# An audio tower on one core: attention over tokens sorted by bucket, with the hash coefficient applied only inside a query block's own keys

## The chip, the cores and the metric

The kernel runs on one core of a Trainium2 chip. The metric is the time of one execution on the device in microseconds, the median of several runs. The core has five engines that run their own instruction streams and meet at semaphores: TensorE (PE, its weight loads shown as PEld), VectorE (DVE), ScalarE (ACT), GpSimd (POOL) and SyncE (SP, which here only issues DMAs). Matmul results land in PSUM, eight banks of 128 partitions x 512 float32 numbers; everything else lives in SBUF.

## What is computed

Two sequences of 4096 tokens with 256 features pass three stages. The first makes tokens from frames of a waveform (matmul, normalisation, GELU). The second is attention with 16 heads of 16 features; queries serve as keys too, and a hash decides a coefficient. The third is a linear layer with eight routed low-rank experts. The part that matters is the attention:

```python
q = (x @ Wq.T + bq).reshape(B, S, H, Dh)          # B 2, S 4096, H 16, Dh 16
v = (x @ Wv.T + bv).reshape(B, S, H, Dh)
bits = (einsum('bshe,en->bshn', [q, 1], hyperplanes) >= 0)   # 6 bits
buckets = sum(bits * 2 ** arange(6))              # 0..63, per token and head
scores = einsum('bhsd,bhtd->bhst', q, q) / sqrt(256)
same = (bucket of s == bucket of t)
attn = softmax(scores * (62 + same), axis=-1)     # 62, or 63 in the same bucket
out = einsum('bhst,bhtd->bhsd', attn, v)
```

So 32 head problems (2 sequences x 16 heads) of 4096 x 4096 scores each have to be made, scaled by 62 or 63, put through an exponential and multiplied by the values. Nothing in it depends on the order of the tokens of a head.

## The kernel before

Every engine has its own program in the function `audio_tower`; the order of all work is written out by hand, with semaphores between the engines.

Token stage. Sixteen groups of 512 tokens run as a two-stage pipeline (`two_stages`): PE makes the projections, DVE normalises, splits the queries into a high and a low float16 part (`split_queries`, `low_parts`, `near_low_parts`, L924 to L933), adds the bias to the values (`group_values`, L938) and makes the bucket codes (`buckets`); SP stores queries, values, norms and codes to DRAM (`leave`, L364 to L371). Between the token stage and the attention the norms give an upper bound for the scores of each query, which is subtracted before the exponential (L977 to L988).

Attention. Heads go in pairs through a loop of 16 rounds. A head is 32 key tiles x 2 halves of 2048 queries, so a pair is `STEPS` = 128 steps and the loop has 2048 steps. In a step keys lie on the partitions and 2048 queries on the free axis. The first 1792 columns of a half get their coefficient by multiplication, the last 256 by two extra matmuls:

- PE makes scores of 1024 columns (`pair_scores`, L759) and 768 columns (`rest_scores`, L768), and twice 256 columns with one-hot contraction rows for "other bucket" and "own bucket" (`masked_scores`, L776 and L777).
- DVE multiplies the 1024 and the 768 columns in PSUM by a uint8 coefficient tile and writes them to SBUF (`scale`, L1107).
- ACT takes exponentials of the 512 masked columns from PSUM (L647) and of the 1792 scaled ones from SBUF, in place (L649), into one of four slots of `work`.
- PE adds probabilities times values (`values`): four float32 matmuls on 32 columns of the array each, first for 2048 columns (L789), then for the 256 extra ones (L792).
- POOL fetches the coefficient rows of a key tile (128 rows of 3584 bytes) with one indirect DMA per two steps (`fetch_coefficients`, L543), paced by a tiny multiplication (L565), and multiplies parts of the next head's operands (`piece`, L520 to L531).
- SP loads the next head's operands while the present one runs (`load_head`), with `v_op` among them (4096 rows of 64 bytes).

Between two heads DVE does extra work: one-hot rows and coefficient rows of the next head (L1040 to L1059, at steps 12 to 18), and the transposed sums, reciprocals and products of the last (L1088 to L1098). PE is two steps ahead of the values:

```python
for n in range(STEPS):
    pair_scores(pair, n + 2)
    values(pair, n)
    rest_scores(pair, n + 2)
    masked_scores(pair, n + 2)
```

Expert stage. Again sixteen groups of 512 tokens (`after_groups`); its first normalisation waits for the last head's result in `hidden`.

## Time and profile before

| | us |
|---|---|
| median of 3 runs | 5732.82 |
| lowest, highest | 5713.94, 5735.61 |
| the profiled execution's own time | 5712.65 |
| its span from first to last instruction | 5710.5 |
| PE, DVE, ACT, POOL busy in the span | 5193.0, 4935.6, 4614.1, 2117.8 |

The page of the profile gives busy time by engine, the span in 40 slices, the chain of work that ended last, and the costliest groups of instructions, each with its idle time and what ended it. "L789" is line 789 of the kernel. A float32 matmul shows as two records. Two durations are to be kept apart: what one instruction takes from its start to its end, and the distance from its start to the start of the next on the same engine. The second is shorter where the next one is not held by a wait, because ends overlap with starts.

### The profile page before, as it was taken

To read this page: it belongs to the slowest core of one execution; us is meant where nothing else is said; L and a number is where in the kernel's file an instruction comes from. 1 tells how busy PE (TensorE), PEld (TensorE's weight loads), DVE (VectorE), ACT (ScalarE), POOL (GpSimd) and SP (SyncE) were. 2 spreads that over 40 slices of the span, in tenths; PEclk is the share of its full clock that TensorE was granted. 3 is DMA by queue.
4 is the path that set the end of the run, shared out by engine and by line. 5 is a ranking of instruction groups with operands and counts; after the bars stand their busy time and mean duration, and the time that the engine had idled before them with its cause. 6 is when DMAs were issued, how large, how long until landed. Compare 5 with 4: busy or idle time off the path is not lost.

```text
span 5710.5 us, 134787 instructions
## 1 busy us (share of the span) xinstructions
PE 5193.0 (91%) x46928; PEld 2226.8 (39%) x46928; DVE 4935.6 (86%) x5634; ACT 4614.1 (81%) x4259; POOL 2117.8 (37%) x3905
## 2 busy tenths in 40 slices
PE   6757999999999999999999999999999999999898
PEld 3432333333333333333333333333333333333366
DVE  6658989998989999899989898998989898989833
ACT  1117989898989989898989898998989898999811
POOL 2213433333434444443433343443444343444211
PEclk7768999999999999999999999999999999999978
DMA  2234444444443444444444444344444444443200
GB/s 67 75 92 112 122 115 120 118 121 118 120 116 106 119 116 123 115 120 118 120 118 120 116 120 116 106 119 114 120 116 122 115 120 118 120 119 100 75 26 33
DMA packets 278575, 620.79 MB, mean 109 GB/s; under 512 B 159395, under 2 KB 198396, under 8 KB 267516
## 3 DMA queue, kind: packets, MB, share of 16 engines
q0 software_dynamic: 81920, 469.83, 27.1%
q1 hardware_dynamic: 195900, 141.36, 11.6%
q8 instruction: 418, 6.85, 0.5%
q14 instruction: 337, 2.76, 0.2%
HBM read 569.13 MB, written 41.94 MB: 107 GB/s over the span
## 4 chain that ended last, share of the span: by engine, by line
PE 76%; issue 11%; DVE 10%; POOL 2%; ACT 0%; DMA 0%; DVEq 0%; POOLq 0%; SPq 0%
PE psum L789 33%; PE psum L759 15%; PE psum L768 14%; DVE work L1107 5%; PE psum L792 4%; PE psum L776 3%; PE psum L777 3%; DVE coeff_sb L1055 1%; PE psum L849 1%; PE psum L843 1%; DVE k_op L1040 1%; PE psum L831 1%; DVE work L880 1%; PE psum L852 1%; POOL work L507 0%
## 5 line engine op out<-in xcount | busy, mean ns | idle before, releaser
L1107 DVE TENSOR_TENSOR work<-psum,coeff 128x1024 f32<-128x1024 f32 (+1 forms) x4096 | 4283.6, 1086 | 401.4 <-PE psum L768 239.1
L649 ACT ACTIVATE work<-work 128x1792 f32<-128x1792 f32 x2048 | 3476.2, 1697 | 304.4 <-DVE work L1107 205.2
L789 PE MATMUL psum<-work,v_op 128*32 128x512 f32 x16384 | 2216.3, 609 | 54.4 <-issue 23.0
L759 PE MATMUL psum<-q_op,k_op 128*128 128x512 f16 x4096 | 1230.2, 382 | 299.6 <-DVE work L1107 229.7
L565 POOL TENSOR_TENSOR pace<-pace 1x1 f32<-1x1 f32 x2048 | 423.8, 207 | 2752.4 <-ACT work L647 2418.2
L647 ACT ACTIVATE work<-psum 128x512 f32<-128x512 f32 x2048 | 1190.3, 581 | 103.5 <-PE psum L777 99.9
L543 POOL DMA_INDIRECT coeff<-coeff_rows,row_of x1024 | 1034.3, 1010 | 271.7 <-POOL pace L565 114.1
L792 PEld LDWEIGHTS psum<-work,v_op 128*32 128x32 f32 x16384 | 550.3, 111 | 1228.2 <-issue 1227.7
L768 PE MATMUL psum<-q_op,k_op 128*128 128x512 f16 (+1 forms) x4096 | 1028.1, 333 | 0.0
L789 PEld LDWEIGHTS psum<-work,v_op 128*32 128x32 f32 x16384 | 331.4, 108 | 999.5 <-issue 940.3
L792 PE MATMUL psum<-work,v_op 128*32 128x64 f32 x16384 | 622.4, 220 | 0.0
L776 PE MATMUL psum<-q_op,k_op 128*128 128x256 f16 x2048 | 560.5, 274 | 0.0
L777 PE MATMUL psum<-q_near,k_op 128*128 128x256 f16 x2048 | 560.4, 274 | 0.0
L759 PEld LDWEIGHTS psum<-q_op,k_op 128*128 128x128 f16 x4096 | 354.5, 98 | 439.7 <-DVE work L1107 300.6
L520 POOL TENSOR_TENSOR q_op<-q_op,nu_b 128x256 f16<-128x256 f16 x496 | 336.1, 678 | 23.5
L768 PEld LDWEIGHTS psum<-q_op,k_op 128*128 128x128 f16 x4096 | 233.1, 97 | 190.6 <-issue 3.8
L776 PEld LDWEIGHTS psum<-q_op,k_op 128*128 128x128 f16 x2048 | 201.4, 98 | 246.2 <-issue 5.8
L501 POOL TENSOR_TENSOR rstd<-var_e,neg_half 128x4 f32<-128x4 f32 x48 | 62.9, 1310 | 440.8 <-DVE var_e L876 440.8
L777 PEld LDWEIGHTS psum<-q_near,k_op 128*128 128x128 f16 x2048 | 201.3, 98 | 24.1
L620 ACT ACTIVATE work<-psum 128x1024 f32<-128x1024 f32 x16 | 16.4, 1024 | 218.8 <-PE psum L697 218.8
L703 PE MATMUL psum<-work,q_op 128*128 128x512 f32 x128 | 86.1, 832 | 19.0 <-ACT work L620 19.0
L623 ACT ACTIVATE work<-psum,bq_sb 128x512 f32<-128x512 f32 x32 | 20.2, 683 | 88.7 <-PE psum L703 88.7
(121 smaller groups left out, 1928.2 us busy)
## 6 DMA issues: line engine op xcount, KB each, us to landing
codes<-code_rows SPq DMA_DIRECT2D x32, 1024.0 KB
k_op<-q_parts SPq DMA_DIRECT2D x128, 128.0 KB
q_op<-q_parts SPq DMA_DIRECT2D x128, 128.0 KB
nu_b<-nu_rows SPq DMA_DIRECT2D x32, 512.0 KB
coeff<-coeff_rows,row_of POOLq DMA_INDIRECT x1024
v_rows<-work SPq DMA_DIRECT2D x16, 512.0 KB, 3.0
q_parts<-work SPq DMA_DIRECT2D x32, 256.0 KB, 3.2
q_near_parts<-work SPq DMA_DIRECT2D x32, 256.0 KB, 3.4
```

Source lines behind the costliest of these rows:

```text
L520: ins = pool.tensor_tensor(to, to, nu_b[:, cols], ALU.mult)
L543: pool.indirect_dma_start(coeff[:, t % C_SLOTS, :], None, coeff_rows[odd], bass.IndirectOffsetOnAxis(row_of[odd][:, t:t + 1], 0)).then_inc ...
L565: pool.tensor_tensor(pace[:, :], pace[:, :], pace[:, :], ALU.mult).then_inc(mixed, 1)
L647: act.activation(work[:, n % P_SLOTS, MULT:], x_masked[n % 2], ACT.Exp, scale=FAR * SCORE).then_inc(masked_exp, 1)
L649: act.activation(work[:, n % P_SLOTS, 0:MULT], work[:, n % P_SLOTS, 0:MULT], ACT.Exp, scale=SCORE).then_inc(probs_ready, 1)
L759: mm = pe.matmul(x_pair[:, j * BANK:(j + 1) * BANK], k_op[odd][:, t * P:(t + 1) * P], q_op[odd][:, q0:q0 + BANK], start=True, stop=True)
L768: mm = pe.matmul(x_rest[:, at:at + width], k_op[odd][:, t * P:(t + 1) * P], q_op[odd][:, q0:q0 + width], start=True, stop=True)
L776: pe.matmul(x_masked[n % 2][:, 0:EXPD], keys, q_op[odd][:, half * HALF + MULT:(half + 1) * HALF], start=True, stop=True)
L777: pe.matmul(x_masked[n % 2][:, EXPD:], keys, q_near[odd][:, half, :], start=True, stop=True).then_inc(masked_ready, 1)
L789: pe.matmul(acc[half][32 * j:32 * (j + 1), :], v_op[odd][:, t, :], probs[:, j, :, :], start=(t == 0), stop=False, tile_position=(0, 32 * j))
L792: mm = pe.matmul(acc[half][32 * j:32 * (j + 1), BANK - EXPD // 4:], v_op[odd][:, t, :], near[:, j, :, :], start=False, stop=(t == TT - 1), ...
L1107: dve.tensor_tensor(work[:, n % P_SLOTS, q0:q0 + width], tile, coeff[:, t % C_SLOTS, half * MULT + q0:half * MULT + q0 + width], ALU.mult) ...
```

## The change

Each head's tokens are sorted by bucket before its attention, and the result is put back in order afterwards. The same bucket then is a contiguous run of tokens. Queries are worked in `CHUNKS` = 8 blocks of 512 (a "chunk"); a step is now four key tiles (512 keys) x one block of 512 queries, so a chunk is 8 steps, a head 64, a pair 128 and the loop again 2048 steps. For a block of 512 queries:

- Its own 512 keys (4 of 32 tiles) can have many equal buckets. DVE multiplies these scores in PSUM in place by the coefficient over 62 (`own_scores`: 128x512, one in two steps), the coefficient tile coming from `coefficient`.
- Keys before and after it can share only the bucket at its edge. Extra contraction rows 64 to 111 carry the product again, divided by 62, multiplied by a mask of "this edge's bucket" on the key side and on the query side. DVE makes them for each chunk (`Prep`: seven `other_keys`, `own_keys`, one or two `edge_queries`, `own_queries`).
- All exponentials are now two of 128x1024 a step, from PSUM, with a constant scale.
- The values of the four key tiles go to the four 32-column parts of the array, and the four partial sums are added once a chunk by four float32 matmuls (`fold_groups`).

Ranks come from one-hots, a running sum on DVE (`hot`, `count`, `mask_counts`, eight each, in the chunks 2, 3 and 4 of the pair's first head), and small matmuls (`rank_starts`, `ranks`). POOL puts the 256-byte payload of each token (query parts, value, code, bound) in order with 32 indirect DMAs per head (`scatter`), and fetches the attended rows back with 32 more (`gather`). SP turns the sorted payload (4096 x 128 two-byte elements) with a transposing DMA (`turn_payload`), spreads the codes over 128 partitions (`widen_codes`) and loads query operands for each chunk (`load_queries`, six DMAs). The payload is made in the token stage: eight more float32 matmuls of 128x256, two activations, and other DVE operations per group.

Core of the diff:

```diff
+            def load_queries(odd, c, also=None):
+...
+            with sp.Fori(0, PAIRS) as pair:
+                for g in range(PAIR_CHUNKS):
+                    sp.wait_ge(exp_done, pair * UNITS + (g * CHUNK_UNITS + 4))
+                    if c < CHUNKS - 1:
+                        load_queries(odd, c + 1, ...)
...
+                    if c == 3:
+                        turn_payload(1 - odd, h + 2)
+                    if c == 4:
+                        widen_codes(1 - odd, pair + odd, h + 2)
+                    if c == 5:
+                        load_payload((h + 2) & (ALL_HEADS - 1))
```

```diff
-            def fetch_coefficients(odd, t):
-                pool.indirect_dma_start(coeff[:, t % C_SLOTS, :], None, coeff_rows[odd], ...)
+            def scatter(odd):
+                for t in range(TT):
+                    pool.indirect_dma_start(pay_sorted, bass.IndirectOffsetOnAxis(rank_put[:, odd, t:t + 1], 0),
+                                            payload[:, t, :].bitcast(UINT16), None).then_inc(scattered[t % SCATTERS], 16)
```

```diff
-                    act.activation(work[:, n % P_SLOTS, MULT:], x_masked[n % 2], ACT.Exp, scale=FAR * SCORE).then_inc(masked_exp, 1)
-                    act.wait_ge(scaled, pair * (2 * STEPS) + (2 * n + 4))
-                    act.activation(work[:, n % P_SLOTS, 0:MULT], work[:, n % P_SLOTS, 0:MULT], ACT.Exp, scale=SCORE).then_inc(probs_ready, 1)
+                    for half in range(2):
+                        u = 2 * n + half
+                        if n % 2 and half == 0:
+                            act.wait_ge(diag_done, pair * (STEPS // 2) + (n // 2 + 1))
+                        else:
+                            act.wait_ge(filled, pair * UNITS + (u + 1))
+                        act.activation(work[:, n % P_SLOTS, half * UNIT:(half + 1) * UNIT], x_slot[SLOT_OF[u]], ACT.Exp,
+                                       scale=FAR * SCORE).then_inc(exp_done, 1)
```

```diff
+            def fill(pair, u):
+                if step == 0 and u % 2 == 0:
+                    pe.wait_ge(prep_ready, pair * PAIR_CHUNKS + (n // CHUNK_STEPS + 1))
+                pe.wait_ge(exp_done, pair * UNITS + (LAST_USE[u] + 5))
                 for j in range(2):
+                    mm = pe.matmul(x_slot[SLOT_OF[u]][:, j * BANK:(j + 1) * BANK], keys[:, c % 2, t * P:(t + 1) * P],
+                                   queries[:, c % 2, side(c, t), :], start=True, stop=True)
+                mm.then_inc(filled, 1)
...
+                    if step == 1:
+                            fold_groups(pair * PAIR_CHUNKS + (g - 1), (g - 1) % 2)
+                        fill(pair, u)
                         values(pair, n)
-                        rest_scores(pair, n + 2)
-                        masked_scores(pair, n + 2)
+                        fill(pair, u + 1)
```

```diff
-                dve.tensor_tensor(work[:, n % P_SLOTS, q0:q0 + width], tile, coeff[...], ALU.mult).then_inc(scaled, 1)
+                def edge(self, where, cols):
+                    m = mask[up, self.n % 2, :]
+                    self.made(dve.tensor_scalar(m, codes[up, self.odd, cols], bounds[...], eye_sb[...], ALU.is_equal, ALU.max))
+                def other_keys(self, k):
+                    m = self.edge(LEFT if k < self.c else RIGHT, cols)
+                    dve.tensor_tensor(keys[up, self.par, cols], m, turned_pay[up, self.odd, cols], ALU.mult)
+            def own_scores(pair, n):
+                dve.scalar_tensor_tensor(x, x, 1.0 / FAR, coeff[:, n // 2 % 2, :], ALU.mult, ALU.mult).then_inc(diag_done, 1)
+            def count(nth, k):
+                dve.tensor_tensor_scan(counts[:, cols], hots[:, cols], ...).then_inc(counted, 1)
+                dve.wait_ge(counted, nth * CHUNKS + (k + 1))
+                dve.tensor_copy(carry[:, 1:2], counts[:, (k + 1) * BANK - 1:(k + 1) * BANK]).then_inc(carried, 1)
```

`self.made` adds a wait of DVE for its own instruction. PSUM now holds three slots of two banks for scores (`X_SLOTS` = 3) and two accumulator banks.

## Rows read from the trace of the kernel before

**Rows 1.** The page: span, and busy time of each engine.
```profile
span 5710.5 us, 134787 instructions
PE 5193.0 (91%) x46928; PEld 2226.8 (39%) x46928; DVE 4935.6 (86%) x5634; ACT 4614.1 (81%) x4259; POOL 2117.8 (37%) x3905
```

**Rows 2.** Stretches: bounds, length, busy us by engine, PEclk, DMA share, GB/s.
```profile
227.40:251.30 23.90, 17.30 (x53) 10.36 (x52) 16.23 (x41) 4.19 (x7) 6.34 (x4) 0.71 0.23 75
465.00:5398.00 4933.00, 4639.73 (x45044) 1868.63 (x45042) 4528.81 (x4467) 4497.80 (x4109) 1956.93 (x3795) 0.99 0.42 116
```

**Rows 3.** Instructions on v_op: first and last start; min/median/max ns.
```profile
L789 PE MATMUL psum<-work,v_op x16384: 592/612/1064, 465.6 to 5397.2; 128*32 128x512 f32 x200
```

**Rows 4.** Timeline, attention loop: start, us, engine, line, operation.
```profile
2029.45 0.58 ACT L647 ACTIVATE work<-psum 128x512 f32<-128x512 f32 x1
2029.67 1.07 PE L789 MATMUL psum<-work,v_op 128*32 128x512 f32 x8
2030.03 1.70 ACT L649 ACTIVATE work<-work 128x1792 f32<-128x1792 f32 x1
2030.55 0.30 PE L792 MATMUL psum<-work,v_op 128*32 128x64 f32 x8
2030.78 0.50 PE L768 MATMUL psum<-q_op,k_op 128*128 128x512 f16 x2
2031.12 0.27 PE L776 MATMUL psum<-q_op,k_op 128*128 128x256 f16 x1
2031.34 0.59 PE L759 MATMUL psum<-q_op,k_op 128*128 128x512 f16 x2
2031.64 0.58 ACT L647 ACTIVATE work<-psum 128x512 f32<-128x512 f32 x1
2034.50 1.29 DVE L1040 TENSOR_SCALAR k_op<-codes,bucket_col 64x4096 f16<-64x4096 bf16 x1
2034.57 1.26 POOL L565 TENSOR_TENSOR pace<-pace 1x1 f32<-1x1 f32 x1 [2.09 <-ACT work L647]
```

**Rows 5.** Groups of DVE by shape: busy us, mean ns, idle before.
```profile
L1107 DVE TENSOR_TENSOR work<-psum,coeff 128x1024 f32<-128x1024 f32 x2048 | 2487.8, 1215 | 71.0 <-issue 38.4 <-PE psum L759 16.5 <-DMA coeff<-coeff_rows,row_of 9.3
L1107 DVE TENSOR_TENSOR work<-psum,coeff 128x768 f32<-128x768 f32 x2048 | 1958.8, 956 | 330.4 <-PE psum L768 239.1
L1044 DVE TENSOR_SCALAR near_add<-codes,bucket_col 64x512 f16<-64x512 bf16 x32 | 15.6, 486 | 1.0
L1045 DVE TENSOR_SCALAR far_add<-codes,bucket_col 64x512 f16<-64x512 bf16 x32 | 11.2, 349 | 0.0
L1176 DVE TENSOR_TENSOR work<-psum,work 128x512 f32<-128x512 f32 x16 | 11.1, 692 | 54.6 <-ACT work L666 54.6
L1082 DVE TENSOR_TENSOR q_near<-q_near,near_add 64x512 f16<-64x512 f16 x1 | 0.4, 422 | 0.0
L1081 DVE TENSOR_SCALAR q_near<-nu_b 64x512 f16<-64x512 f16 x1 | 0.3, 289 | 0.0
```

**Rows 6.** The indirect DMAs, and DVE beside them: min/median/max ns.
```profile
L543 POOL DMA_INDIRECT coeff<-coeff_rows,row_of x1024: 946/982/1822, 452.1 to 5379.6; - x171
L1055 DVE TENSOR_SCALAR coeff_sb<-codes,bucket_col x64: 1153/1153/1173, 445.8 to 5146.4; 64x1792 uint8<-64x1792 bf16 x64
L1044 DVE TENSOR_SCALAR near_add<-codes,bucket_col x32: 353/484/822, 443.7 to 5133.8; 64x512 f16<-64x512 bf16 x32
```

**Rows 7.** DMA while 4096 rows of 64 bytes land (2015 to 2022).
```profile
DMA packets 4353, 2.02 MB, mean 288 GB/s; under 512 B 4124, under 2 KB 4124, under 8 KB 4250
q1 hardware_dynamic: 4196, 1.09, 76.4%
```

**Rows 8.** Timeline of the token stage and of the stage's end.
```profile
202.09 3.62 PE L708 MATMUL psum<-q_op,work 128*128 128x256 f32 x16
213.89 0.27 PE L722 MATMUL psum<-powers_sb,coeff 96*128 96x16 f16 x4
219.54 1.02 ACT L620 ACTIVATE work<-psum 128x1024 f32<-128x1024 f32 x1 [14.10 <-PE psum L697]
404.82 0.65 SPq L371 DMA_DIRECT2D code_rows<-coeff  x1
436.62 0.57 SPq L461 DMA_DIRECT2D nu_b<-nu_rows  x1
5405.76 1.97 PE L825 MATMUL psum<-eye_sb,work 128*128 128x128 f32 x8 [7.88 <-DVE work L880]
```

More of the change, by code:

```diff
@@ L117, in audio_tower @@
[L117 to L120 removed]
+        side_cols = sb("side_cols", [P, TOKENS // P, HEADS, 2], FP16)
+        keys = sb("keys", [P, 2, SEQ], FP16)
+        turned_pay = sb("turned_pay", [P, 2, SEQ], FP16)
+        codes = sb("codes", [P, 2, SEQ], FP16)
+        queries = sb("queries", [P, 2, 3, BANK], FP16)
+        nu_b = sb("nu_b", [P, 2, BANK], FP16)
@@ new lines, in _ @@
+            for k in range(CHUNKS):
+                hot(0, k)
+            for k in range(CHUNKS):
+                count(0, k)
+            total(0)
+            for k in range(CHUNKS):
+                mask_counts(0, k)
+            start_columns(0)
+            keep_ranks(0)
+            for piece in Prep(0, 0).pieces(None):
+                piece()
+            with dve.Fori(0, PAIRS) as pair:
+                head_pair(pair)
+            sums_copied(ALL_HEADS * CHUNKS - 1, 1)
+            attended(ALL_HEADS * CHUNKS - 1, CHUNKS - 1, None).then_inc(att_ready, 1)
```

961 lines of the change are left out of this document (561 added, 400 removed).

## The prediction, made before the changed kernel was run

> **What bounds the kernel now.** First the page's busy shares: PE 91%, DVE 86%, ACT 81% [rows 1]. Three engines are near the top, so shares decide nothing, and the stages have to be told apart. The matmuls on `v_op` bound the attention loop: first at 465.6 us, last at 5397.2 [rows 3], 4932 us for 2048 steps, or 2.41 us a step. Over that stretch PE is busy 4640, DVE 4529 and ACT 4498 of 4933 us at a granted clock of 0.99, the chip's 2.4 GHz level [rows 2]. So 86% of the time is a loop in which three engines are each above 91% busy.
>
> The timeline gives what a step costs each engine, taken from start to start [rows 4]. PE: four value matmuls 0.88 us (2029.67 to 2030.55), the four on the masked part 0.23, 768 columns of scores 0.34, two of 256 columns 0.22, and 1024 columns at the same price per column 0.45: 2.12. ACT: 512 columns 0.58 and 1792 columns 1.61: 2.19. DVE: 1.215 + 0.956 less the overlap of their ends, some 2.03 [rows 5]. An undisturbed step is the distance from one L647 to the next, 2.19 us. The missing 0.22 us per step (14 us per head) is work that DVE does once a head, for example L1040 with 1.29 us: DVE has no room for it, so it delays everyone.
>
> **What the change does to a step of the loop.** The count of steps and of exponentials stays 2048 and 2048 x 2048 columns. All numbers below are per chunk of 8 steps, 512 chunks in all.
>
> PE loses the extra value matmuls and 256 of 2304 score columns. Scores are 2048 columns at 0.34/768 us, 0.91; values 0.88; together 1.79 a step and 14.3 a chunk [rows 4]. It gains `fold_groups`, four float32 matmuls with 128x128 weights: eight such records take 1.97 us [rows 8], four matmuls are 1.0 (one record each) to 2.0 (two), and I take 1.2 as their 32 columns are few. The 64 rank matmuls of a pair cost 0.27/4 each [rows 8], 4.3 a pair, 0.3 a chunk. PE: 15.8.
>
> ACT does 16 exponentials of 1024 columns from PSUM. Between the two distances above lies (1.61 - 0.58)/1280 us a column, so 0.99 each; the other end is the 1.02 us of L620, a copy of that shape from PSUM [rows 8], less the 0.09 us by which L649 overlaps its follower, 0.93. I take 0.96: ACT 15.4 (14.9 to 15.8).
>
> DVE loses the whole scaling and gets many short instructions. `own_scores` has the shape of L1176, 0.69 us [rows 5], four times: 2.7. `coefficient`, four one-source float16 operations, by L1045 (0.35) and L1081 (0.29): 1.2. An `other_keys` is one such operation, which DVE waits for, and a float16 product as L1082, 0.42: 0.71 to 0.77, and 0.90 by L1044, whose 0.49 stands right behind a full-width operation. I take 0.70, since a product's end overlaps the next start: 4.9 for seven. `own_keys`, 1.75 `edge_queries` and `own_queries`: 2.2. Copy of the sums 0.69, reciprocal and product about 0.5. DVE: 12.2, on average. Once a pair come 8 `hot` (0.3), 8 `mask_counts` (0.42) and 8 `count`. No row shows the running sum. It is at least a pass at one column a cycle, 0.69, and by the price of L1107's 1024 columns, as if each of the 512 took two, 1.22. I take 1.22, because each element needs the sum before it; the cheap end would save 68 us in the whole kernel. With the small copy and the waits a `count` is 1.42, eight are 11.4. The Trainium skill (DVE: opcode table, instruction layouts, handler registers and perf-mode slots, section Datapath and trigger behaviour) says that the scan program runs at half throughput, which would be the upper value; no trace here shows it yet.
>
> So PE 15.8, ACT 15.4, DVE 12.2 plus 1.1 as its share of the pair's work. The longest is PE, just ahead of ACT. What couples them: PE fills slot u once ACT is through with slot u-3, and of every four units one must also pass DVE (`own_scores`). From the end of an exponential to a filled unit takes PE about 0.6, DVE's part another 0.9, and ACT wants the unit after two exponentials, 1.9. The room is 0.4 us, every other step. Between two `own_scores` DVE has two to three pieces of `Prep` (up to 3 x 0.70 and a coefficient 0.3), the copy of the sums 0.69 and `own_scores` itself: 3.8 in 4.0 us. It just fits; at the first chunk of a head three more small copies stand in the way. I add 0.5 a chunk for these: 16.3.
>
> Not hidden is `count`: in that chunk DVE needs 12.2 + 11.4 = 23.6, 7.3 over the 16.3, once a pair, and ACT stands for it as it does for L1040 now. `hot` (14.6) and `mask_counts` (15.6) fit.
>
> The loop: 16 x (16 x 16.3 + 7.3) = 4290 us, against 4932.
>
> **What lies before and behind the loop.** The token stage has a period of 23.9 us with PE busy 17.3 and DVE 16.2, and a granted clock of 0.71 [rows 2]. It gains eight matmuls as L708, 3.6 us [rows 8], in PE's gaps. DVE loses four passes and gains others of the same size; new is the chain token queries, high parts (ACT, 1 and 1.9 us), low parts, about 5 us at the end of the group, of which I count 2 as lengthening the period: 30 us (10 to 100). The stores grow to 2 MB a group in 8192 pieces of 256 bytes. While 4100 pieces of 64 bytes land beside coefficient rows the queues move them in some 6 us [rows 7], so 8192 larger ones take 10 to 15 of the 24.
>
> Between the stages the old kernel needs from 404.8 to 465.6 us, the last 29 from 436.6 on for operand set-up [rows 3, 8], which goes. New, in a chain: last payload store 10, norms' bounds back and turned 8, set-up 6, one-hots, sums and masks of the first pair 2.4 + 11.4 + 3.4 and ranks 7, 32 indirect DMAs of 0.98 [rows 6] and a landing 34, payload turned and loaded 12, codes 8, first `Prep` 10: 112. So the loop starts at 465.6 + 30 + 112 - 29 = 579.
>
> Behind it: 5712.65 - 5397.2 = 315 as now, and 37 for storing the last head and fetching it back with 32 indirect DMAs.
>
> **Queues that are passed.** POOL: 64 indirect DMAs a head, 63 us, in a head of 134 us; it is at most half used, and nobody waits on it up to 2 us each. SP: per chunk six DMAs. In chunk 3 it also issues the sorted `v_op`, 4096 two-byte codes and the transposing DMA, in chunk 4 it waits for that DMA with the next `load_queries` ahead of the wait, but its data behind the transposition in the same rings. The queries are wanted some 23 us after chunk 3's issue, of which they take 3 and the small-piece loads 6 to 8: the transposition has about 12 us for its 1 MB. I cost it at nothing. The nearest row moves 2.0 MB in 7 us in small pieces [rows 7]; how a transposing one runs, none shows. The Trainium skill (DMA: Bandwidth & Descriptors, section Latency and other measured facts) gives 261 GB/s for it, which would be 4 us and change nothing in the sum.
>
> **The sum.** 579 + 4290 + 315 + 37 = 5221 for an execution like the profiled one, whose 5712.65 is 0.35% under the median; so 5240.
>
> **Rivals.**
>
> 1. DVE pays for POOL. One engine's instruction can hold up the other's: a tiny L565 that started 0.07 us behind L1040 took 1.26 us instead of 0.18 [rows 4], and L1044 went up to 0.82 [rows 6]. The Trainium skill (SBUF — State Buffer, section Who interferes with whom) says that DVE's two-port modes and GpSimd lock each other out for whole instructions, whichever issues first. In the new loop 14 such one-source operations a chunk stand beside a POOL that issues DMAs 47% of the time; if each then lost 0.5 us, DVE would need 3.3 more, 16.6 with its share, a chunk would be near 17.5 and the count chunk 10 over: 16 x (16 x 17.5 + 10) = 4640, in all 5590. Against it: 64 executions of L1055 lie between 1153 and 1173 ns, though POOL issued L543 for a fifth of the loop [rows 2, 6]. Chance 0.09.
>
> 2. Slower: the transposition is late. If it moves pieces of 32 bytes at the pace of the 64-byte ones, 32768 pieces at 6 us per 4100 are 48 us, and at three times that pace 16. Past 12 us each us delays chunk 5 of every head. It decides the sign from 27 us on: (27 - 12) x 32 = 480. At 30 us the kernel takes 5240 + 576, about 5820. For it: no row shows one, and SP stands in its own queue. Against it: 12 us is room for several ordinary megabytes. Chance of over 27 us 0.12.
>
> 3. The slack is better than I think, PE and ACT overlap fully at 15.4 and the sum runs cheaply: below 4960, chance 0.05.
>
> **How the numbers follow.** My case, everything near its price: chance 0.71. Its ends: chunk 15.4 and 4 us over in the count chunk, 4010 for the loop, 4960; chunk 17.3 (edges by L1044, two-record folds), 4570 for the loop, and 60 more ahead, 5580. Rival 1 0.09, rival 2 0.12, rival 3 0.05, and 0.03 for a stall of about 14 us a head, no change. To leave out no more than 2 in 10 the range goes from 4960 to 5700. A measurement tells 0.5% from no change. Faster by more: 0.71 + 0.09 + 0.05 = 0.85, I say 0.84; within 0.03; slower 0.13.
>
> **What the profile after would show.** Right: a loop of about 4290 us, ACT's exponentials 0.96 apart and busy above 90%, PE's idle time ended by ACT. `count` at 1.22 us and once a pair some 7 us in which ACT waits for `own_scores`. First value matmul near 579. Wrong: PE or DVE waiting for a DMA of `queries` or `turned_pay` once a head (rival 2); one-source DVE operations near 0.8 us beside POOL's issues (rival 1); a granted clock well under 0.99 in the loop, which would make PE's 15.8 longer; a token stage of much more than 26 us a group.

## The result: faster by 1.1%, where 8.6% was forecast

The changed kernel takes 5664.72 us (median of four runs, 5664.31 to 5675.1) beside 5730.69 for the kernel before on the same chip: a ratio of 0.9894, with a 95% interval of 0.9871 to 0.9918. In a later group of runs, those of the experiments, it takes 5634.56 us beside 5717.35: 0.9853 (0.9837 to 0.9869). The forecast was 5240. The sign was right and the time lies inside the range given (4960 to 5700), but of the 491 us of gain 66 came.

The page of the kernel after, the lines that answer to [rows 1]:

```profile
span 5662.5 us, 99529 instructions
...
PE 5012.6 (89%) x29906; PEld 1611.2 (28%) x29906; DVE 4257.2 (75%) x10040; ACT 4032.9 (71%) x4291; POOL 2277.2 (40%) x2346
```

The attention loop as one stretch and its value matmuls, which answer to [rows 2, 3] (columns as there):

```profile
631.00:5306.00 4675.00, 4402.62 (x27660) 1202.48 (x27662) 3830.92 (x8776) 3870.06 (x4109) 2065.22 (x2165) 0.98 0.37 66
```

```profile
L898 PE MATMUL psum<-work,v_op x16384: 592/616/1064, 631.3 to 5306.1; 128*32 128x512 f32 x200
```

VectorE gave back 698 us of work in the loop (4529 to 3831) and ScalarE 628 (4498 to 3870), but the loop only shrank by 257 us (4932 to 4675). In [rows 2] all three engines were above 91% busy; here PE is 94% busy, DVE 82%, ACT 83%. The waits of the kernel after say who stops whom (total us, times, longest):

```profile
ACT work L743 <- DVE psum L1304: 675.5, 760, 3.4
...
PE psum L887 <- ACT work L743: 198.2, 318, 2.4
...
ACT work L743 <- PE psum L887: 185.2, 69, 93.2
...
DVE turned_pay L1057 <- DMA pay_rows<-turned_pay: 83.9, 15, 19.2
```

ScalarE waits 676 us for `own_scores` (L1304). That is a strong suspect, but when it was left out (below) less than a third of this time came back.

Against the sum of the prediction the profiled execution is late by 52 us at the first value matmul (631.3 against 579), by 385 in the loop (4675 against 4290), and by 4 behind it (356 against 352). To see where in the loop, take the start of every sixteenth exponential of L743: that is the length of each of the 16 chunks of a pair, here averaged over 16 pairs, in us. This table is worked out from the trace and not a view of the profile:

```
chunk of the pair    0    1    2    3    4    5    6    7    8    9   10   11   12   13   14   15   sum
after             23.0 16.9 18.9 26.9 18.6 16.5 16.7 17.7 17.2 17.1 16.9 16.9 16.6 16.6 16.2 19.6  292
predicted         16.3 16.3 16.3 23.6 16.3 16.3 16.3 16.3 16.3 16.3 16.3 16.3 16.3 16.3 16.3 16.3  268
```

Three things stand out: the two ends of a pair (0 and 15), the ranking (`hot` in chunk 2, `count` in 3, `mask_counts` in 4), and half a microsecond everywhere else. Stretches of one pair of the kernel after, columns as in [rows 2]: its chunks 0, 2, 3, 4, 6 and 13.

```profile
2086.66:2108.25 21.59, 16.72 (x94) 4.29 (x94) 12.53 (x30) 15.20 (x17) 6.11 (x7) 0.84 0.29 51
2124.96:2143.80 18.84, 17.36 (x105) 4.39 (x104) 16.74 (x40) 15.09 (x18) 14.19 (x15) 1.00 0.17 27
2143.80:2170.12 26.32, 19.09 (x104) 4.48 (x104) 24.57 (x48) 15.09 (x18) 1.29 (x1) 0.94 0.61 65
2170.12:2189.55 19.43, 18.60 (x104) 4.61 (x104) 16.28 (x41) 15.30 (x17) 0.00 (x0) 0.91 0.23 74
2206.04:2222.75 16.71, 16.71 (x146) 5.83 (x148) 13.05 (x31) 15.00 (x18) 0.00 (x0) 1.00 0.10 23
2325.26:2341.74 16.48, 16.48 (x105) 4.56 (x104) 13.81 (x32) 15.00 (x18) 2.95 (x5) 1.00 0.47 89
```

In the ordinary chunks (the last two) PE is busy for the whole of 16.71 and 16.48 us, ACT for 15.00, DVE for 13.1 to 13.8. In the counting chunk DVE is busy for 24.57 of 26.32. In chunk 0 no engine is full: 16.7, 12.5 and 15.2 of 21.59, and TensorE's granted clock is 0.84 where it is 1.00 in the ordinary chunks.

### The profile page after: what moved, and what is told of

It reads as the page before. It is cut to its first block, busy times and chain, and to the rows that moved or that the text cites. A ratio compares the mean times of both kernels' runs of the same rounds, so it can differ in the third digit from the quotient of the medians.

```text
span 5662.5 us, 99529 instructions
## 1 busy us (share of the span) xinstructions
PE 5012.6 (89%) x29906; PEld 1611.2 (28%) x29906; DVE 4257.2 (75%) x10040; ACT 4032.9 (71%) x4291; POOL 2277.2 (40%) x2346
## 4 chain that ended last, share of the span: by engine, by line
PE 45%; DVE 25%; issue 15%; ACT 7%; DMA 3%; SPq 3%; POOL 1%; DVEq 1%; ACTq 0%; POOLq 0%
PE psum L898 19%; PE psum L887 19%; DVE mask L1245 8%; ACT work L743 6%; DVE psum L1304 4%; DVE counts L1185 3%; DVE coeff L1296 2%; PE psum L906 2%; SPq L428 2%; DMA pay_rows<-turned_pay 2%; DVE hots L1177 1%; PE psum L968 1%; PE psum L962 1%; DMA code_rows<-keys 1%; DVE keys L1252 1%
## 5 line engine op out<-in xcount | busy, mean ns | idle before, releaser
L743 ACT ACTIVATE work<-psum 128x1024 f32<-128x1024 f32 x4096 | 3853.0, 1037 | 873.5 <-DVE psum L1304 675.5
L887 PE MATMUL psum<-queries,keys 128*128 128x512 f16 x8192 | 2265.3, 388 | 345.7 <-ACT work L743 198.2
L887 PEld LDWEIGHTS psum<-queries,keys 128*128 128x128 f16 x8192 | 609.0, 101 | 2607.0 <-ACT work L743 2126.8
L1245 DVE TENSOR_SCALAR mask<-codes,bounds,eye_sb 64x512 f16<-64x512 f16 x2248 | 982.9, 437 | 389.9 <-ACT work L743 308.1
L636 POOL DMA_INDIRECT pay_sorted<-payload,rank_put x1056 | 1046.0, 991 | 322.1 <-issue 322.1
L645 POOL DMA_INDIRECT att_tok<-att_sorted,rank_get x1024 | 1008.9, 985 | 307.3 <-issue 307.1
L1304 DVE SCALAR_TENSOR_TENSOR psum<-psum,coeff 128x512 f32<-128x512 f32 x1024 | 714.9, 698 | 171.4 <-PE psum L887 150.2
L1252 DVE TENSOR_TENSOR keys<-mask,turned_pay 64x512 f16<-64x512 f16 x1799 | 761.3, 423 | 61.3
L898 PEld LDWEIGHTS psum<-work,v_op 128*32 128x32 f32 x16384 | 325.4, 109 | 888.3 <-issue 676.2
L632 POOL TENSOR_TENSOR pace<-pace 1x1 f32<-1x1 f32 x65 | 13.5, 208 | 692.6 <-DVE rank_put L1206 389.0
L710 ACT ACTIVATE turned_pay<-work 128x1024 f16<-128x1024 f32 x16 | 16.9, 1056 | 212.3 <-DVE work L1043 212.3
## 6 DMA issues: line engine op xcount, KB each, us to landing
pay_rows<-turned_pay SPq DMA_DIRECT2D x64, 512.0 KB, 11.9
```

The costliest lines, as they stand in the source:

```text
L636: pool.indirect_dma_start(pay_sorted, bass.IndirectOffsetOnAxis(rank_put[:, odd, t:t + 1], 0), payload[:, t, :].bitcast(UINT16), None).the ...
L645: pool.indirect_dma_start(att_tok[:, t, :], None, att_sorted, bass.IndirectOffsetOnAxis(rank_get[:, odd, t:t + 1], 0)).then_inc(gathered[t ...
L743: act.activation(work[:, n % P_SLOTS, half * UNIT:(half + 1) * UNIT], x_slot[SLOT_OF[u]], ACT.Exp, scale=FAR * SCORE).then_inc(exp_done, 1)
L887: mm = pe.matmul(x_slot[SLOT_OF[u]][:, j * BANK:(j + 1) * BANK], keys[:, c % 2, t * P:(t + 1) * P], queries[:, c % 2, side(c, t), :], star ...
L898: mm = pe.matmul(acc[c % 2][32 * j:32 * (j + 1), :], v_op[:, odd, t, :], work[:, n % P_SLOTS, j * BANK:(j + 1) * BANK], start=(step == 0), ...
L1245: self.made(dve.tensor_scalar(m, codes[up, self.odd, cols], bounds[up, self.odd, where, self.c:self.c + 1], eye_sb[up, SHIFT:SHIFT + 1], A ...
```

## The experiments

They ran in four groups, in which the kernel before took 5716.7 to 5721.8 us, so their times can be set beside each other; the base is the kernel after itself, run in the second of these groups. On which chip the result above was measured isn't known. "Loop" is from the first exponential of the attention loop to its last.

### The base, and the kernel before once more

> The kernel after itself, on the chip of the other runs of this call, unchanged. On the first chip the first exponential came 628.3 us after the start; in four variants of it, whose first half is the same code, it came at 582.9 to 594.0. Theory A (the longer first stage belonged to that chip or that execution): the first exponential comes at 583 to 595 us, the loop takes the same 4676 us, and the time is 5600 to 5630 us. Rival B (the variants' other layout of code or memory made them faster): 625 to 630 us and 5650 to 5665.

Measured: 5634.56 us, first exponential at 593.6 us (628.3 in the first trace), and from there to the last 4676.2 us (4676.3 in the first). The loop repeats to 0.1 us; the first stage is shorter by 35 us, and what follows the loop longer by 4. Theory A, with the time 5 us above its range.

> The kernel before itself, for a trace from the same chip. Theory A (its loop of pairs too pays for each turn): the first and the last chunk of a pair are together longer than two ordinary ones by 8 to 12 us, as read from the starts of the exponentials; and the first exponential comes within 5 us of the 465 us of the first trace. Rival B: the first stage is shorter on this chip for this kernel too, by 20 to 45 us.

Measured: 5713.07 us (one run), first value matmul at 468.0 us against the 465.6 of [rows 3]: theory A. So the kernel before doesn't share the shorter first stage; what is shorter belongs to what the change added there. Its chunks of 8 steps: the first of a pair 24.0 us, the first of the odd head 21.5, the last 21.1, a middle one 17.9. Beside two middle ones the ends of a pair cost 9.3 us, but beside the odd head's first only 24.0 + 21.1 - 21.5 - 17.9 = 5.7. The old loop paid for its turns too, though less.

### Ranking left out of the loop

```diff
-                        if 0 <= k < CHUNKS:
-                            hot(pair + 1, k)
...
-                        if 0 <= k < CHUNKS:
-                            count(pair + 1, k)
...
-                        if 0 <= k < CHUNKS:
-                            mask_counts(pair + 1, k)
```

> The loop leaves out, of every pair, the comparison of codes with buckets (hot, 8 passes), the counting scan with its carry (count, 8), the masking of counts (8) and the load of the codes; the ranks of pair 0 serve all pairs, so the output is in the wrong order. Theory A (VectorE paces the three chunks of a pair in which this work lies, and nothing covers it): the hot chunk falls by 2.6 us, the count chunk by 10.6, the mask chunk by 2.3, 15.5 a pair and 248 us in all, so 5664.7 becomes about 5415; the chunk positions 2, 3 and 4 of a pair read 16.3 to 16.9 us like the rest. Rival B (these chunks are long for another reason, such as the scatter or the queue of loads that falls into them): positions 2 to 4 keep over a third of their excess, and the time stays above 5500. The prediction had put 7.3 a pair on this work, 117 us: at that price 5548.

Measured: 5407.11 us; the loop takes 4464.1 us, 212 less than the base, 13.3 a pair. Chunks 2, 3 and 4 read 16.9, 17.4 and 16.3. The excess is the ranking's own, as theory A has it (chunk 3 stays 0.5 above what it had for the rest); but the 5415 was counted from the first time, 5664.7, and from the 5634.6 of these runs the step is 227 us, not 248.

### Ranking spread over the pair

```diff
+            COUNTING = {
+                71: [(hot, 0)], 72: [(hot, 1)], 79: [(count, 0)], 80: [(hot, 2)], 87: [(hot, 3)], 95: [(count, 1)],
+                96: [(hot, 4)], 103: [(count, 2)], 104: [(hot, 5)], 111: [(hot, 6)], 112: [(hot, 7)], 119: [(count, 3)], 127: [(count, 4)],
+                15: [(count, 5)], 16: [(mask_counts, 0)], 23: [(count, 6)], 24: [(mask_counts, 1)], 31: [(count, 7)],
...
```

(keys are steps of the pair; what is done from step 71 on ranks the pair after next, so its codes are loaded in chunk 7)

> The same work as the kernel after, and the same result; only the ranking of a pair is laid elsewhere: comparisons (hot) and counting scans (count) for the pair after next begin in the odd head, at most one scan a chunk, in its last step, and end in the next even head, where the masks lie in the first or last step of a chunk. Theory A (ranking costs what it does because two chunks' worth of scans lies in one chunk, and VectorE has 1.5 to 3 us free in each of the others): chunk position 3 falls from 26.9 to 17 to 18, the others grow by at most 0.5, a pair falls by 9 to 13 us, and the time against the kernel after of this call by 150 to 210 us. Rival B (VectorE is full in every chunk, so that ranking costs its 2.3 us a block wherever it lies): the pair stays within 3 us, 50 us or less in all.

Measured: 5430.34 us; loop 4466.6, chunk 3 at 17.5. With all of the ranking in place the loop is as short as with none of it (4464.1). Theory A, and more: spread out, the ranking costs 0.2 us a pair (0.9 more in the chunks 1 to 15, and 0.7 less in chunk 0, whose length varies from pair to pair for a reason given below). Its price in the kernel after is nearly all a matter of where it stands.

### Two pairs in a turn of the loop

A turn is one pass through the body of the loop: in the kernel after, each engine jumps back once a pair, 15 times in all.

```diff
-            with dve.Fori(0, PAIRS) as pair:
-                head_pair(pair)
+            with dve.Fori(0, PAIRS // 2) as two:
+                head_pair(two * 2)
+                head_pair(two * 2 + 1)
```

(and the same for ScalarE and TensorE)

> The loops of TensorE, ScalarE and VectorE each hold two pairs of heads in a turn, so that there are 8 turns, not 16; all else is as in the kernel after. Theory A (the 10 us that the first and the last chunk of a pair take beyond an ordinary one are the price of a loop's turn: issue after the back-branch, the table load of ScalarE): half of the 160 us goes, about 5585 us, and pair starts alternate between distances of about 292 and 282. Rival B (they are work at the pair's start: the wait for the last values, the first chunk's preparation behind the folded sums): nothing changes, 5655 to 5675. Rival C (bigger loop bodies cost more instruction fetches): above 5680.

Measured: 5548.93 us; loop 4596.2, 80 less than the base. In mid-turn chunk 15 takes 16.7 us and the chunk 0 behind it 17.0; in the base, beside a turn, they take 19.8 and 23.6 on average. The test `pair > 0` and the other branches that depend on the pair are still there in mid-turn, so it is the turn itself that costs (23.6 - 17.0) + (19.8 - 16.7) = 9.7 us (the expectations below have 9.8). The first pair has no turn ahead of it, and its chunk 0 takes 16.5 us in the base. The timeline of the kernel after at a turn (start, us, engine, line, operation, and in brackets the idle time before):

```profile
2083.76 0.36 DVE L1296 TENSOR_SCALAR coeff<-codes,key_code 128x512 f16<-128x512 f16 x1 [2.12 <-issue]
...
2085.37 1.28 ACT L743 ACT_TABLE_LOAD   x1 [1.72 <-issue]
...
2087.74 0.60 PE L887 MATMUL psum<-queries,keys 128*128 128x512 f16 x2 [1.87 <-ACT work L743]
...
2092.14 1.03 PE L887 MATMUL psum<-queries,keys 128*128 128x512 f16 x2 [3.79 <-issue]
...
2093.10 1.93 PE L898 MATMUL psum<-work,v_op 128*32 128x512 f32 x8
2093.21 1.02 ACT L743 ACTIVATE work<-psum 128x1024 f32<-128x1024 f32 x1 [2.78 <-PE psum L887]
...
2095.72 1.02 ACT L743 ACTIVATE work<-psum 128x1024 f32<-128x1024 f32 x1 [1.48 <-PE psum L887]
...
2096.96 0.70 DVE L1304 SCALAR_TENSOR_TENSOR psum<-psum,coeff 128x512 f32<-128x512 f32 x1 [6.75 <-PE psum L887]
```

Every engine stops by itself and at another moment: DVE from 2081.6 for 2.1 us, ACT from 2083.6 to 2086.6 for 1.7 and a table load of 1.28, PE from 2088.3 for 3.8. ACT's stop makes PE wait 1.87, and PE's stop makes ACT wait 2.78 and DVE 6.75. And something else happens that no list of waits names: TensorE, which had idled 1.87 us for ACT and then begun its own stop, is granted half the clock (0.50, the 1.2 GHz level) for 6.8 us (columns as in [rows 2]):

```profile
2088.40:2095.23 6.83, 3.09 (x11) 0.47 (x12) 1.71 (x5) 3.05 (x4) 0.47 (x1) 0.50 0.42 95
```

The four value matmuls of a step (eight records) take 1.93 us in this stretch (2093.10) in place of 1.07. Which of the stops counts, three kernels with one engine's loop doubled alone tell:

> The kernel after with two pairs a turn on TensorE alone; ScalarE and VectorE turn for each pair. Two pairs a turn on all three had brought 80 us in the loop, from 5634 us. Theory A (TensorE's own turn, which the trace shows as about 3.8 us of issue with nothing waited for, is what all wait for): 60 to 80 us less, 5555 to 5575. Rival B (the turns of three engines follow one another, since each engine's queue of work is shorter than the stop, and their times add): 20 to 40 us less, 5595 to 5615. Rival C (ScalarE's or VectorE's turn alone sets it): no change.

Measured: 5577.68 us, loop 4615.9: 60 less. Theory A's size, at the edge of its range; but the next run shows that TensorE's turn isn't what all wait for.

> The same with two pairs a turn on ScalarE alone, whose turn shows a table load of 1.28 us and 1.7 us of issue in the trace. Theory A (TensorE's turn decides): within 10 us of 5634. Rival B (the turns add up): 8 x 3 us = 24 us less, about 5610. Rival C (ScalarE's decides): 60 to 80 us less, 5555 to 5575.

Measured: 5594.49 us, loop 4627.9: 48 less. Twice what rival B gives, and theory A falls. The whole turn of ACT is 3.0 us of idle and load, but without it 8 turns give back 6 us each.

> The kernel after with two pairs a turn on VectorE alone. TensorE alone had taken 60 us off the loop, ScalarE alone 48, all three 80, of 4676 us. Theory A (each engine's turn falls at another moment and delays the chain in part): 10 to 45 us off the loop, 5590 to 5625 in all. Rival B (VectorE's turn lies beside the others' and costs nothing): within 8 us of 5634.

Measured: 5635.87 us, loop 4678.3, 2 more than the base: rival B. VectorE's turn lies beside the other two. Those two make each other dearer, as the chunks at a pair's boundary show (averages in us, worked out from the traces; the last column is the time in the two chunks for which the granted clock was at the 1.2 GHz level):

```
at the boundary                            chunk 15  chunk 0   sum   at 1.2 GHz
none of the three turns (8, e2_two_pairs)      16.7     17.0   33.7      0.0
ACT and DVE turn (8, e8_pe_two)                19.8     16.7   36.4      0.0
PE and DVE turn (8, e9_act_two)                16.7     20.9   37.6      0.9
all three turn (15, r_after)                   19.8     23.6   43.4      9.3
```

ACT's turn costs 2.7 us where PE doesn't turn, PE's 3.9 where ACT doesn't, and both 9.7, which is 3.1 more than the sum. What is there only when both stop one behind the other is the low clock. In the 60 turns of four traces (`after`, `r_after`, `e1_no_ranking`, `e11_token_rows`) chunk 0 takes 21.6 us on average where the clock was low for 3.4 us, 22.4 for 6.8, 24.1 for 10.2 and 24.4 for 13.7. So the clock is the likely cause of these 3 us, and of the 6 us that ACT's 3.0 give back; no run changes the clock alone.

### Other keys in one pass

```diff
-                    m = self.edge(LEFT if k < self.c else RIGHT, cols)
-                    dve.tensor_tensor(keys[up, self.par, cols], m, turned_pay[up, self.odd, cols], ALU.mult)
...
+                        dve.scalar_tensor_tensor(keys[part, self.par, cols], codes[part, self.odd, cols], bounds[part, self.odd, where, self.c:self.c + 1],
+                                                 turned_pay[part, self.odd, cols], ALU.is_equal, ALU.mult)
```

> Six of the seven blocks of other keys of a chunk are written in one pass of VectorE (compare and multiply at once, on the 48 partitions that matter, with no wait between) where there were two passes of 0.44 and 0.37 us with a wait between; the result is the same. Estimate for the new pass: 0.55 to 0.70 us. Theory A (VectorE's turn-round, not TensorE or ScalarE, holds the ordinary chunk at 16.3 to 16.9 and the ranking chunks far above): an ordinary chunk falls by 0.4 to 1.0 us, the three ranking chunks and the first of a pair by 1 to 1.5 each, in all 10 to 16 a pair, 5400 to 5500 us. Rival B (TensorE and ScalarE hold the ordinary chunk, VectorE only waits beside them): the 12 ordinary chunks stay within 0.1 us and only the ranking chunks gain, 3 to 5 a pair, 5585 to 5620 us.

Measured: 5534.97 us, loop 4576.8: 99 less, between the two theories. The new pass is dearer than estimated:

```profile
L1258 DVE SCALAR_TENSOR_TENSOR keys<-codes,bounds,turned_pay 48x512 f16<-48x512 f16 x1542 | 1144.9, 762 | 285.5 <-ACT work L743 256.0
```

0.762 us in place of 0.437 + 0.423 and a wait. Of the 6.2 us a pair 1.4 are in chunk 0, 1.6 in chunk 2 and 0.9 in chunk 4, where DVE is late; of the others most change by 0.3 or less and a few by up to 0.6, most of them downwards. This alone doesn't decide what holds an ordinary chunk.

### Without the same-bucket coefficient

```diff
-                        if n % 2 and half == 0:
-                            act.wait_ge(diag_done, pair * (STEPS // 2) + (n // 2 + 1))
...
-                    if step % 2 == 0:
-                        coefficient(pair, n + 1)
-                    else:
-                        own_scores(pair, n)
```

> Leaves out the same-bucket coefficient of a query block's own keys (the 0.35 to 0.42 us comparison and the 0.69 us product in PSUM, 4 of each a chunk), and ScalarE waits for the scores alone; the weights of same-bucket keys are then the plain ones. Theory A (the chain from scores over VectorE's product to ScalarE holds the ordinary chunk a little above the 15.0 us that sixteen exponentials of 0.935 us start to start make): an ordinary chunk falls to 15.0 to 15.8, the ranking chunks to below 20, and the time to 5250 to 5400 us. Rival B (TensorE's own matmuls hold it): ordinary chunks stay at 16.3, and only the ranking chunks fall, to about 5500.

Measured: 5427.65 us, loop 4475.2: 201 less, and a time between the two theories. Ten of the sixteen chunks read 16.5 us, one of them (14) 0.4 more than with the coefficient; chunk 6 grows by 0.6 to 17.3, and chunk 4 only falls from 18.5 to 18.2. The gain is in chunk 3 (26.7 to 21.1), 2 (18.9 to 16.5), 0 (23.2 to 20.9) and some half a microsecond in chunks 8 to 11. An ordinary chunk of this kernel (columns as in [rows 2]), and its PE timeline:

```profile
2179.47:2196.00 16.53, 16.53 (x112) 4.63 (x104) 9.53 (x24) 15.62 (x17) 12.57 (x14) 1.00 1.05 109
```

```profile
2179.87 1.04 PE L884 MATMUL psum<-queries,keys 128*128 128x512 f16 x4
2180.84 1.06 PE L895 MATMUL psum<-work,v_op 128*32 128x512 f32 x8
2181.84 1.04 PE L884 MATMUL psum<-queries,keys 128*128 128x512 f16 x4
2182.80 1.07 PE L895 MATMUL psum<-work,v_op 128*32 128x512 f32 x8
2183.80 0.60 PE L884 MATMUL psum<-queries,keys 128*128 128x512 f16 x2
2184.24 0.97 PE L903 MATMUL psum<-fold,sums 128*128 128x32 f32 x8
2185.05 0.60 PE L884 MATMUL psum<-queries,keys 128*128 128x512 f16 x2
```

DVE has lost 4 us of work in this chunk and waits, PE is busy 16.53 of 16.53 at a granted clock of 1.00 (the 2.4 GHz level). A step is 0.97 for the scores (2179.87 to 2180.84) and 1.00 for the values (to 2181.84), 1.97 us; eight are 15.8, and the fold adds 0.81 (2184.24 to 2185.05), 16.6 in all. So in an ordinary chunk TensorE is the bound: rival B for those chunks. The 676 us for which ScalarE waited on `own_scores` bought 201 when they were taken away.

### Fewer indirect DMAs on GpSimd

```diff
-                for t in range(TT):
+                for t in range(SCATTERS):
                     pool.indirect_dma_start(att_tok[:, t, :], None, att_sorted,
```

(and the same for the scatter in the loop)

> In the loop only 4 of the 32 tiles of a head are scattered by rank and 4 of 32 gathered back, so GpSimd issues 8 indirect transfers of about 1 us a head in place of 64; the rest is left out, and the output is that of other rows. Theory A (GpSimd's work lies beside all else and costs VectorE only the 21 ns by which the mean comparison is above its shortest): less than 25 us less than 5634. Rival B (the prediction's first rival: VectorE and GpSimd exclude each other, so that VectorE's chain is long by what GpSimd does): 80 us less or more, and the shorter passes of VectorE (0.44, 0.37 us) fall by over 10%.

Measured: 5554.94 us. 33 of the 80 us lie behind the loop (the last gather), the loop is 4626.9, 49 less: between the two. The one-hots, from the kernel after and from this one (min/median/max ns):

```profile
L1177 DVE TENSOR_SCALAR hots<-hots,bucket_col x128: 336/529/591, 662.4 to 5073.4; 128x512 f16<-128x512 f16 x128
```

```profile
L1177 DVE TENSOR_SCALAR hots<-hots,bucket_col x128: 342/353/356, 632.5 to 4996.0; 128x512 f16<-128x512 f16 x128
```

A one-source pass of 0.353 us takes 0.529 in its median while GpSimd issues indirect DMAs in the same chunk (POOL 14.19 of 18.84 us in chunk 2 above). Other passes feel it less: `mask` takes 422 ns on average here against 437, the two-source product 423 against 423, and in chunks 9 to 12 one is 0.3 longer and three are 0.2 to 0.6 shorter. The Trainium skill (SBUF — State Buffer, section Who interferes with whom) says that the port pair shared by the two engines is an exclusive lock; the traces agree as far as one-source passes grow beside GpSimd, but don't tell a lock from a slower pass. In the base a `mask` takes 416 ns on average where no GpSimd instruction overlaps it and 451 where one does, a one-hot 353 and 491. The 49 us of 4676 are the price of seven in eight of the indirect DMAs, with their traffic.

### The payload stored token by token

```diff
-    pay_rows = nc.dram_tensor("pay_rows", (HEADS, TOKENS, PAY + 8), UINT16).ap()[:, :, 0:PAY]
+    pay_rows = nc.dram_tensor("pay_rows", (TOKENS, HEADS, PAY), UINT16).ap()
...
-                    sp.dma_start(pay_rows[:, bass.ds(g * GROUP + k * P, P), :].rearrange("h p c -> p h c"), staged[:, k, :, :].bitcast(UINT16)).then_inc(pay_stored, 16)
+                    sp.dma_start(pay_rows[bass.ds(g * GROUP + k * P, P), :, :], staged[:, k, :, :].bitcast(UINT16)).then_inc(pay_stored, 16)
```

> The kernel after with the payload kept in DRAM token by token, so that a store writes 4096 bytes in a row for each token where it wrote sixteen rows of 256 bytes at sixteen places; same bytes, same result. The loads of a head still read rows of 256 bytes. Theory A (the first stage is held by the landing of these stores, for which VectorE waits 52 us in all in the trace of this chip): the first exponential comes 45 to 75 us earlier than the 594 us of the unchanged kernel, and the time falls from 5634 to 5560 to 5590. Rival B (the chain of engines holds the stage, and the wait would only move to the next link): less than 20 us, 5615 to 5634.

Measured: 5573.7 us (0.9733, 0.9705 to 0.976), first exponential at 543.6: 50 earlier than the base and 46 earlier than in `e13_dve_two`, whose first stage is the unchanged one on this run's own chip. The wait of L1057 for the store is gone. Issues of the store, KB each and median us to landing, in the base and here:

```profile
pay_rows<-turned_pay SPq DMA_DIRECT2D x64, 512.0 KB, 10.8
```

```profile
pay_rows<-turned_pay SPq DMA_DIRECT2D x64, 512.0 KB, 4.1
```

The same 512 KB land in 0.4 of the time (11.9 us was the median in the first trace), and the loads of a head, which now pick rows of 256 bytes 4 KB apart and not 272 bytes, are as fast as before (6.8 us to landing in both). Theory A.

### All of it together

> The spread ranking, the one-pass other keys and two pairs a turn together; same result as the kernel after. Theory A (three separate costs that add up, down to TensorE's own 16.3 to 16.5 us a chunk): loop 16 x (16 x 16.6 + 5) = 4330 us, time 5250 to 5310 us. Rival B (gains overlap, since each only gives VectorE back the same time): no better than the best two, 5380 us or more.

Measured: 5316.28 us, 0.9294 (0.9277 to 0.9312), loop 4351.5. That is 6 us above the range of theory A and 64 below that of B. Against the base the three alone gave 210, 99 and 80 off the loop, 389; together 325, so a part is shared.

> As the version with all three changes, but four pairs a turn, so 4 turns in place of 8; same result. Theory A (each turn of the loop costs 9.8 us, as the difference between the chunks beside a turn and those in mid-turn showed, whatever the length of the body): 4 x 9.8 = 39 us less than the 5316 us of two pairs a turn, about 5277. Rival B (the cost of a turn grows with the length of the body, or the longer program costs fetches in mid-turn): 5300 us or more.

Measured: 5273.14 us, 0.9222 (0.9207 to 0.9238), loop 4305.8, 46 less than with two pairs a turn (39 had been expected). Theory A; in `e6_all_three` the two chunks beside a turn take 44.0 us against 33.3 in mid-turn, 10.7 a turn, with the clock at its 1.2 GHz level for 12.2 us.

> Spread ranking, one-pass other keys, eight pairs a turn (2 turns) and the payload kept token by token, together; same result. Theory A (all causes add): from 5273 us with four pairs a turn, 2 x 9.8 = 20 less for the turns and 45 to 75 less for the first stage, 5180 to 5210. Rival B (a body of eight pairs costs fetches in mid-turn, or the first stage doesn't move): 5240 or more.

Measured: 5203.01 us, 0.9098 (0.908 to 0.9116), with the loop at 4286.2 us and the first exponential at 552.1. Theory A. Its loop as one stretch:

```profile
555.00:4838.00 4283.00, 4269.05 (x27648) 1207.47 (x27646) 3670.54 (x7240) 3868.08 (x4094) 2218.46 (x2165) 1.00 0.41 72
```

TensorE is busy 4269 of 4283 us. Here the loop ends: at 16.7 us a chunk, by matmuls alone as the profile counts them. This version beats both kernels, the one before by 9.0% and the one after by 7.7% (5203.0 against 5634.6).

## Why the prediction was wrong

In the order of its sum, in us of the whole kernel:

- **Start of the loop, 579; measured 631 in the first trace and 597 in the later one** (first exponential 593.6, and the value matmul 3 us behind). The set-up chain was right in sum: from the issue of the stage's last store, that of the codes, to the first value matmul 144 and 143 us, where 61 + 83 had been reckoned. The token stage was the miss: 30 forecast, 82 and 49 measured (the codes of the last group are stored at 487.4 and 454.0 us, against 404.8 in [rows 8]). The step that failed is the sentence that the stores "take 10 to 15 of the 24": the four of a group need 18.9 us from the first one's issue to the last one's landing in the first trace, 16.8 in the later one and 6.6 in rows of 4096 bytes (medians), and VectorE waits for them (84 and 52 us in all). The 2 us a group that the prediction had from its longer chain didn't show: with the wide rows a group takes 23.2 us, where the old stage took 23.9. Stored in rows of 4096 bytes, the start comes 50 us earlier, which is all of the stage's growth in the later trace.
- **The turn of the loop, not in the sum; measured 146** (15 x 9.7). The prediction read an undisturbed step and "work that DVE does once a head" as all that there was, and wrote no term for what happens between two pairs. It was to be seen: the old loop's first and last chunks are long too, and ACT has a table load for each turn. Of the prediction's signs of being wrong one bears on it, the granted clock: it was 0.98 over the loop, which looks harmless, but it was at the 1.2 GHz level for 208 of the 4675 us (89 in the old loop), 8.5 of them on average in each chunk 0.
- **The ranking, 7.3 a pair; measured 13.3**, 96 us in all. The price of the scan was right: 1.283 us in the median against 1.22, and a `count` with its copy 1.5 against 1.42. The Trainium skill's half throughput (DVE: opcode table, instruction layouts, handler registers and perf-mode slots, section Datapath and trigger behaviour) fits: 2.5 ns a column. What failed is the base to which it was added: DVE's chunk was 12.2 in the sum and is 13.1 to 13.8, so 13.8 + 8 x 1.5 = 25.8, and 26.3 was measured. One term of the 12.2 is to blame above all: an `other_keys` is a mask of 0.437 us and a product of 0.423, 0.8 to 0.9 from its start to the next start and not 0.70, and a chunk has seven. And "`hot` (14.6) and `mask_counts` (15.6) fit" is refuted: DVE is busy 16.7 and 16.3 us in these chunks, which take 18.9 and 18.6. Without the coefficient, which takes 4 us off VectorE, chunk 2 takes 16.5, so VectorE holds it; chunk 4 stays at 18.2, with TensorE busy throughout and the granted clock at 0.93 in one that was looked at (2621.17 to 2639.52 of `e4_no_own`).
- **The ordinary chunk, 16.3; measured 16.9 on average**, the remaining 144 us. The prediction had PE at 15.8 and added 0.5 of coupling with DVE. PE itself needs 16.5 to 16.7: its step is 1.97 us, not 1.79 (values 1.00 and not 0.88, scores 0.97 and not 0.91), which makes 1.4 a chunk, less 0.4 for the fold, 0.8 and not 1.2 (15.8 + 1.4 - 0.4 = 16.8). The values' 0.88 was read from one group in [rows 4] that another kind of matmul followed. With the coefficient gone the chunk stays at 16.5, so the coupling that was reckoned in detail matters in the loaded chunks alone.
- **Behind the loop, 352; measured 356.** Right.
- **What was costed at nothing.** The transposing DMA lands 9.9 us after its issue, and in the loop no engine but GpSimd waits for a DMA: rival 2 falls. GpSimd's indirect DMAs cost 49 us by the experiment; rival 1 had 350. ScalarE's sixteen exponentials of 1024 columns take 15.00 us, 0.94 each, where 0.96 was taken; they don't bound the ordinary chunk.

The pieces give 52 + 146 + 96 + 144 + 4 = 442, and 5662.5 - 5221 is 441.5; they had to, since the 144 are what the others leave. The prediction's "512 chunks in all" is a slip that costs nothing: 32 heads of 8 chunks are 256, and the sum goes by 256. The direction was right, and half of the mechanism: in an ordinary chunk VectorE no longer sets the pace and TensorE does; in the loaded chunks VectorE still does, and the coefficient costs 201 us. The sum was made for a loop of like chunks without ends, each filled to the average; the kernel has a turn every 16 chunks and puts a pair's extra work in three of them. Once both are smoothed out and the other keys are made in one pass, the loop takes 4286 us, where the prediction had 4290. That match is partly luck, as PE's chunk was reckoned 0.9 too short and 0.5 and the ranking's 7.3 a pair were added to it.

**What stays open.** How the stop of a turn divides between the branch and the fetching of code behind it, what the low clock costs by itself (3 us of a turn's 9.7 by the table above, but no run isolates it), what holds chunk 4 at 18.2 without the coefficient, and why the stores landed more slowly in the first trace (84 against 52 us of waiting). The smaller excesses around the start of the odd head (17.7 in chunk 7, 17.2 in chunk 8) weren't tried, nor why chunk 14 reads 16.1 in the base, less than TensorE's own 16.5.

## What to carry to other kernels

Once three engines are nearly balanced, price the loop by its worst chunks and its ends: lay the starts of one regular instruction side by side over a whole turn, in the kernel before, and ask of each irregular distance whether the change keeps it. Work that fits on average can cost in full when it stands in one place and nearly nothing when it is spread (here 13.3 us a pair against 0.2). A wait in the list isn't what its removal brings: 676 us of waiting brought 201, because the next engine's own total stands behind it, and a stop of 3.0 us gave back 6, most likely because it came just ahead of another engine's stop and the clock fell. So look at the granted clock in short stretches and not at its mean over the loop.

## What the runs showed of the hardware

- The turn of a long loop cost 9.7 us with three engines turning, 3.9 with PE and DVE, 2.7 with ACT and DVE (8, 4 and 2 turns fewer gave 80, 46 and 20 us, and a body of eight pairs cost nothing extra in mid-turn). The trace shows it as 3.8 us of issue on PE, 1.7 us and a table load of 1.28 on ACT, 2.1 on DVE.
- TensorE's granted clock fell to 0.50 (the 1.2 GHz level) for 6.8 us in the turn that is shown, after it had waited 1.87 us for ACT, at the start of its own stop of 3.8 us. It stayed at 1.00 in all 8 boundaries of `e8_pe_two` in which ACT turned and PE didn't.
- Stores of 512 KB took 10.2 to 11.9 us to landing in rows of 256 bytes (medians of four traces) and 4.1 in rows of 4096 bytes. The Trainium skill (DMA: Bandwidth & Descriptors, section Specifications) puts the limit for full rate at 512 bytes, below which a transfer reads before it writes; the two rows agree, though no run here lies near the limit.
- The running sum over 512 columns took 1.283 us, and one pass of compare and multiply over 512 float16 columns 0.762, hardly less than the two passes that it replaces (0.437 and 0.423) and the wait between them.
- A one-source VectorE pass of 0.353 us took 0.529 in its median beside GpSimd's indirect DMAs; passes with two tensor sources took 0.423 with and without them.
